# Far-pair projections from a GpSimd copy of A written twice: one 64x128 matmul in place of two 64x64

**Profile.** One profiled execution on the slowest core, in us unless ns is written; L12 is line 12 of the kernel. 1 busy time (PEld: TensorE's weight loads), 2 busy tenths in 40 slices (PEclk: granted clock), 3 DMA queues, 4 the chain that ended last, 5 costly groups with the idle time before them and its releaser, 6 DMA issues.

```text
span 58.7 us, 323 instructions; the slowest of 8 cores (57.4 to 58.7 us)
## 1 busy us (share of the span) xinstructions
PE 4.3 (7%) x128; PEld 3.7 (6%) x128; DVE 35.4 (60%) x17; POOL 0.2 (0%) x4
## 2 busy tenths in 40 slices
PE   0021063950000000000000000000000000000000
PEld 0020043940000000000000000000000000000000
DVE  0008709999999999999999999999500000000000
POOL 1000000000000000000000000000000000000000
PEclk9999999999955555555555555555555555555555
DMA  0797989389999999999999999999999999999800
GB/s 0 188 240 151 304 318 436 151 368 408 430 374 341 346 346 369 352 363 363 341 346 335 357 346 374 363 357 341 329 352 368 352 357 363 352 357 352 296 28 6
DMA packets 3025, 18.37 MB, mean 313 GB/s; under 512 B 336, under 2 KB 592, under 8 KB 1104
## 3 DMA queue, kind: packets, MB, share of 16 engines
q10 hardware_dynamic: 2448, 16.78, 79.8%
q1 hardware_dynamic: 576, 1.57, 10.4%
HBM read 1.57 MB, written 16.78 MB: 313 GB/s over the span
## 4 chain that ended last, share of the span: by engine, by line
DVE 53%; DMA 10%; DVEq 4%; PE 2%; SPq 1%; issue 0%
DVE products_sb L112 53%; DMA aw_sb<-aw_near 10%; DVEq L42 4%; PE ps_proj L99 2%; SPq L70 1%; SPq L69 1%
## 5 line engine op out<-in xcount | busy, mean ns | idle before, releaser
L112 DVE TENSOR_TENSOR products_sb<-ps_proj,head_sb 128x2048 f32<-128x2048 f32 (+2 forms) x17 | 35.4, 2157 | 6.4 <-PE ps_proj L99 6.4
L99 PE MATMUL ps_proj<-aw_sb 64*64 64x64 f32 x120 | 3.8, 315 | 4.2 <-DMA aw_sb<-aw_near 3.2
L99 PEld LDWEIGHTS ps_proj<-aw_sb 64*64 64x64 f32 x120 | 3.4, 220 | 4.6 <-DMA aw_sb<-aw_near 3.4
L99 PE MATMUL ps_proj<-head_sb 64*64 64x64 f32 x8 | 0.5, 339 | 4.1 <-DMA head_sb<-head 4.1
L99 PEld LDWEIGHTS ps_proj<-head_sb 64*64 64x64 f32 x8 | 0.3, 203 | 4.1 <-DMA head_sb<-head 4.1
L140 POOL MEMSET const-bfloat16-1.0<- 128x1 bf16 x1 | 0.1, 101 | 0.0
L140 POOL MEMSET const-uint8-127<- 128x1 uint8 x1 | 0.1, 101 | 0.0
L140 POOL MEMSET const-float32-0.0<- 128x1 f32 x1 | 0.1, 98 | 0.2 <-issue 0.2
L140 POOL MEMSET const-float32-1.0<- 128x1 f32 x1 | 0.1, 98 | 0.0
## 6 DMA issues: line engine op xcount, KB each, us to landing
products<-products_sb ACTq DMA_DIRECT2D x15, 1024.0 KB, 11.9
aw_sb<-aw_far SPq DMA_DIRECT2D x1, 768.0 KB, 7.6
products<-products_sb ACTq DMA_DIRECT2D x1, 768.0 KB, 5.2
head_sb<-b_rest SPq DMA_DIRECT2D x1, 384.0 KB, 3.8
products<-products_sb ACTq DMA_DIRECT2D x1, 256.0 KB, 5.3
head_sb<-head SPq DMA_DIRECT2D x1, 192.0 KB, 3.3
aw_sb<-aw_near SPq DMA_DIRECT2D x1, 192.0 KB, 6.1
```

What stands on the lines that cost most here:

```text
L99: last = nc.tensor.matmul(ps_proj[half * ROWS:(half + 1) * ROWS, q, h, k * E:(k + 1) * E], a, w, start=True, stop=True)
L112: nc.vector.tensor_tensor(products[:, a:z].rearrange("p (h g e) -> p h g e", h=2, e=E), proj.to_broadcast(shape), b.to_broadcast(shape), A ...
```

**Timings so far.**

- measured runs: 60.87 and 61.49 us, median 61.18 us
- profiled execution: 60.47 us, span of its slowest core 58.7 us (cores 57.4 to 58.7)
- busy: DVE 35.4 us (60%), PE 4.3 us (7%, 128 matmul records), PEld 3.7 us, POOL 0.2 us
- HBM: 1.57 MB read, 16.78 MB written, 313 GB/s over the span
- chain that ended last: DVE 53%, DMA 10%, DVEq 4%, PE 2%

**Computes.**

```python
proj = jnp.einsum('bfe,fde->bfd', inputs_A, W)
p = proj[:, :, None, :] * inputs_B[:, None, :, :]
return p.reshape(B_, F_ * F_, E_)          # B x 1024 x 64
```

**Patch.** GpSimd waits for `aw_far`, then copies A of pairs 4 to 15 into a new tile with each 64-column block written twice, side by side. TensorE waits for this copy in place of the load, and takes the doubled block as a 64x128 stationary operand, so that one matmul fills all 128 partitions of PSUM. Pairs 0 to 3 keep their two 64x64 matmuls. W is still read from `aw_sb`. The loads, the multiplications and the stores are as before.

```diff
+    FAR = 1 + NEAR
...
+        a_twice = sb("a_twice", [P, PAIRS - FAR, 2, ROWS])
...
+        a_doubled = sem("a_doubled")
...
+        @block.gpsimd
+        def _(pool):
+            pool.wait_ge(aw_far_loaded, 16)
+            once = aw_sb[:, NEAR:, 0:ROWS].rearrange("p j (o r) -> p j o r", o=1)
+            nc.gpsimd.tensor_copy(
+                a_twice[:, :, :, :],
+                once.to_broadcast([P, PAIRS - FAR, 2, ROWS])).then_inc(a_doubled, 1)
+
...
                 elif q == 2:
-                    pe.wait_ge(aw_far_loaded, 16)
+                    pe.wait_ge(a_doubled, 1)
...
+                        if j >= FAR:
+                            both = a_twice[rows, j - FAR, :, :].rearrange("p o r -> p (o r)")
+                            last = nc.tensor.matmul(ps_proj[:, q, h, k * E:(k + 1) * E],
+                                                    both, w, start=True, stop=True)
+                            continue
                         for half in range(P // ROWS):
```

**Outcome.** Run time went down by 2.9%.

The changed kernel takes 59.13 us (median, 58.85 to 59.25) beside 60.84 us before (60.65 to 61.99): ratio 0.9708, 95% interval 0.9675 to 0.9742, thus 1.7 us or 2.9% faster. The profiled execution took 59.13 us, with a span of 57.3 us on its slowest core (cores 56.6 to 57.3).

The account below looks back on a forecast made before the run. The prediction took the stores, at some 352 GB/s, to bound the kernel. TensorE's saving and GpSimd's copy summed to 0.0 us on the path, so it forecast 61.2 us, range 60.5 to 62.1 us.

Parts of the forecast that it names:

- The stores bound the kernel.: From about 13 us to the end: DMA engines full at some 352 GB/s, VectorE's last product some 16 us before the last store lands.
- The copy takes 1.7 us at VectorE's pace, twice that at half the pace, and hides behind pairs 1 to 3.: Ahead of the far pairs: GpSimd's copy, 1.7 to 3.4 us, makes the first far group ready before VectorE wants it at 15.4 us.
- Half the records, so perhaps half of the 2.84 us.: TensorE's far pairs: 48 matmul records in place of 96, so perhaps 1.4 us of 2.84 us goes.
- The sum on the path is 0.0 us, also for what TensorE saves.: On the path that sets the end: TensorE's saving and GpSimd's added copy both count 0.0 us.
- The strongest way to a slower end: GpSimd holds up VectorE.: During the copy, SBUF access: pair 2's product over 2 us late, end about 62.6 us; slower by over 2% given 0.08.

**Why the prediction was wrong.**

Forecast: 61.2 us, no change; measured: 59.13 us beside 60.84, a ratio of 0.971. The main cause is one packet of 16,384 bytes of instructions, which comes with TensorE's program of 64 matmuls and not with that of 40. The packet took 0.90 to 1.13 us of one of the core's 16 DMA engines, and then one engine ended the core's stores alone: the tail, from the end of the sixteenth-last data packet of the stores to the end of the last, was 1.6 to 2.6 us. With 40 matmuls there is no packet, and the tail is 0.4 to 1.4 us. Leaving 24 matmuls out of the kernel before, with neither copy nor wide matmuls, took the packet away and gave the same gain (58.96 us, ratio 0.968). Putting 24 matmuls that nothing reads behind the changed kernel's own brought the packet and 1.2 us back (60.35 us).

The DMA packets of the traces also date the delay. Sixteen 4-byte packets close each store, as many as the core has DMA engines. In the kernel before, the last of the sixteen came at most 0.7 us behind the fifteenth (median 0.05) in the stores that closed ahead of the instruction packet, and 0.4 to 2.5 us behind it (median 1.6) in all those that closed after it, on every core. In the changed kernel it was never more than 0.52 us. So one engine falls behind when the packet comes and doesn't catch up before the end. The trace doesn't name a packet's engine, so that the late engine is the one that fetched is inferred from the moment. No matmul waited for the packet: it started when the last of the 128 matmul records had started, on all eight cores. What it brought, and whether the program uses it, isn't shown.

The steps, in the order of the argument:

- *The stores bound the kernel.* Right: 352 GB/s in mid-span before and after, and VectorE done some 16 us ahead of the end. But the engines were not full to the end, as the argument had it: it treated the stores as one stream of 16 engines, and the failed step hangs on that. The lag of the late engine, 1.6 us in the median, stood to the end, and the other 15 didn't take over its share.
- *The copy takes 1.7 us at VectorE's pace, twice that at half the pace, and hides behind pairs 1 to 3.* Right: 1.46 us, and the fifteen 1 MB multiplications had no idle time before them.
- *Half the records, so perhaps half of the 2.84 us.* Wrong, and off the path: the 48 wide records took 5.38 us, 112 ns for each (5.38 / 48) where the narrow ones took 30 ns (2.84 / 96). TensorE's busy time rose from 4.3 to 6.8 us while the kernel became faster.
- *The sum on the path is 0.0 us, also for what TensorE saves.* This step failed. For TensorE's part it counted what the matmuls take to run and not the fetch that comes with the longer program; in place of 0.0 us the shorter program was worth 1.7 us. The page before had the line, an instruction queue with 1 packet and 0.02 MB, and the last stretch of 16.8 us at a DMA share of 0.82 was read as an average; cut into half microseconds it shows the bulk ending at about 55.5 us and then one engine's worth, 16 to 33 GB/s, for 2 us.
- *The strongest way to a slower end: GpSimd holds up VectorE.* It didn't: the 1 MB multiplications took 2278 ns on average beside 2282 ns before, and the two that ran while GpSimd copied took 2280 and 2279 ns on the slowest core. The Trainium skill, "SBUF — State Buffer", section "Who interferes with whom", says that a VectorE instruction with at most one SBUF input, outside the two-port modes, doesn't contend with GpSimd; here one input is in PSUM, and the trace agrees.

TensorE's granted clock, which had fallen to 0.5 (1.2 GHz) in mid-span on four cores of the profile before and stayed at 1.0 (2.4 GHz) after, isn't the cause: with four matmuls left out of the kernel before the clock was 1.0 on all eight cores in every run, and the time 60.99 us.

What stays open is the size. The packet's own time is about 1 us, the whole gain 1.7 us. Part of the difference is seen right behind the packet: on each core of the kernel before one store packet of 8 KB starts 0.014 to 0.015 us ahead of its end and takes 0.70 to 0.73 us, where the median of all is 0.37 us and no other takes over 0.6 us. The ratio also went with the moment at which the packet falls: 0.999 with four matmuls left out and 1.003 with the copy but narrow matmuls, where it started 10 to 14 us after the first load; 0.9945 and 0.991 with 24 and 88 matmuls added to the changed kernel, at 15 to 17 us; 0.976 with the last group of matmuls of the kernel before merely started later, at 18 to 19 us; 0.971 without a packet. With that later start the lag of the last engine behind the fifteenth was also smaller, 0.9 us in the median beside 1.6 us. Why an early packet costs more than a late one was not tried further; that the early narrow matmuls of the last group themselves cost part of it isn't excluded.

**What to carry to other kernels.**

Where transfers bound a kernel, look at two places that averages hide: a line for an instruction queue among the DMA queues, and the last few microseconds of DMA cut finely enough to see whether all 16 engines end together. A longer program can cost DMA time even for an engine that is off the path; here 40 matmuls in place of 64 were worth 1.7 us, though TensorE worked longer. If the program can't be made shorter, starting its last part later may help: holding back the last group of matmuls until VectorE's sixth product moved the fetch with it and gave a ratio of 0.976 with the same work.

**What the runs showed of the hardware that was not expected.**

- Instructions came in a packet of 16,384 bytes on the core's own DMA engines: once with 120 or 128 matmul records (and as many weight loads), twice with 256, not at all with 80. The Trainium skill, "Runtime: NRT & Kernel Launch", section "Instruction fetch mechanics", tells of refills in blocks of 16 KiB over a DMA queue of the sequencer's, at a cost that is mostly hidden. The block size agrees with the trace. The cost was hidden from TensorE, whose last matmul record had started on every core of the kernel before when the packet did, and not from the stores: 1.2 us when the packet was put back.
- The delay of one DMA engine wasn't shared out: on the slowest core of the kernel before 0.04 to 0.08 of the 16 engines were busy in the last 2 us, which is one engine's worth (1/16 = 0.06). "DMA: Bandwidth & Descriptors" of the Trainium skill, section "Why a DMA increments its semaphore by 16 and not by 1", says that the engines of one transfer finish independently, and the lone engine agrees.
- Two packets, some 15 us apart, cost no more than one (60.25 and 60.35 us), and the second didn't add to the lag of the engine that was already late.
- Wide 64x128 stationary operands ran at 112 ns a record and the 64x64 ones of the kernel before at 30 ns, so a wide record, which does the work of two narrow ones, took nearly twice as long as those two. Width alone isn't the reason: the 24 matmuls put behind the changed kernel have 64x64 operands as well and took 112 ns a record (48 in 5.38 us). They all read the same 64 partitions and write the same 64, where the narrow ones of the kernel before go through all four combinations of the two halves in turn.
